# Attention step one product deeper, pointwise convolution in 32 bits, and the low half of x moved from GpSimd to VectorE

### Which function is being tuned?

```python
# token part, x: (16, 64, 2048)
h = conv1d(x, conv_in_w, stride=1, pad=3)                  # 7 taps, 64 -> 128 channels
h = gelu(groupnorm1(h, gn1_w, gn1_b))
h = conv1d(h, dw_w, stride=2, pad=2, groups=H) + dw_b      # depthwise, 5 taps
h = conv1d(h, pw_w)                                        # pointwise, 128 x 128
h = gelu(groupnorm1(h, gn2_w, gn2_b))                      # (16, 128, 1024)
# attention on _layernorm(h), 32 heads
q_c = rmsnorm(hidden @ w_qa, g_qa)                         # 384 wide
kv = hidden @ w_kva; k_c = rmsnorm(kv[..., :128], g_kva)   # 128 wide, and 64 for the rotary part
q = q_c @ w_qb; k_nope, v = split(k_c @ w_kvb)
attn = softmax((q_nope . k_nope + rope(q_rope) . rope(k_rope)) * scaling)
h = h + (attn @ v) @ w_o
# experts: top 2 of 8, rank 16
h = h + base_and_experts(_layernorm(h))
```

### What was edited?

Four things change. In the token stage the depthwise result and the pointwise weights stay in 32 bits: one product of 32 bits for each half of the columns instead of three of 16, no `dw_h` and `dw_l`. The five taps of VectorE stand in one block. `x_low` moves from GpSimd to VectorE, behind the latents' low halves. TensorE's order at the end of an iteration becomes project(1), turned latents, pointwise, turned keys, and ScalarE's order follows it. In attention the latent product of slot s moves into slot s + 1, behind its scores; the output product moves to the end of the slot, and SyncE turns the rotary part of slot s + 1 ahead of the probabilities of slot s.

```diff
@@ token stage, ScalarE
                 if isinstance(i, int) and i == 0:
-                    weights_high("pw")
+                    act.wait_ge(w_loaded["pw"], 16)
+                    act.activation(keep["pw"][:, :], raw["pw"], ACT.Copy, scale=GN_SCALE).then_inc(pw_scaled, 1)
...
+                if ok(0):
+                    copy_y1(i, p, 3)
+                if ok(AHEAD) and (not isinstance(i, int) or i != -1):
+                    x_high(i - AHEAD, p)
+                if ok(PROJ):
+
+                    b = i - PROJ
+                    act.wait_ge(proj_done, b + 1)
...
                 if ok(TAIL):
                     b = i - TAIL
                     act.wait_ge(kn_done, b + 1)
                     act.activation(keep["kc_h"][:, bass.ds(b * P, P)], k_n[:, :], ACT.Copy, scale=KC_S
                                    ).then_inc(kc_hi, 1)
-                if ok(0):
-                    copy_y1(i, p, 3)
...
-                if ok(MID):
-                    b = i - MID
-                    act.wait_ge(dw_step, b * DW_TAPS + DW_TAPS)
-                    need(act, pw_done, b * 2, 2 * B)
-                    act.activation(dw_h[:, :], dw[:, :], ACT.Copy, scale=DW_S).then_inc(dw_hi, 1)
-                if ok(AHEAD) and (not isinstance(i, int) or i != -1):
-                    x_high(i - AHEAD, p)
@@ token stage, GpSimd
-                if ok(AHEAD) and (not isinstance(i, int) or i >= 0):
-                    x_low(i - AHEAD, p)
@@ token stage, VectorE
+            def x_low(b, p):
+                dve.wait_ge(x_hi, b + 1)
+                dve.tensor_tensor(x_l[p][:, :], x_f[:, :], x_h[p][:, :], ALU.subtract).then_inc(x_lo, 1)
...
                 if ok(MID):
-                    tap(i - MID, 0)
-                    tap(i - MID, 1)
+                    for k in range(DW_TAPS):
+                        tap(i - MID, k)
                 if ok(0):
                     stats1(i, p, 2)
                 if ok(TAIL):
                     latent_norms(i - TAIL)
-                if ok(MID):
-                    tap(i - MID, 2)
...
-                if ok(MID):
-                    tap(i - MID, 3)
-                    tap(i - MID, 4)
...
-                if ok(MID):
-                    b = i - MID
-                    dve.wait_ge(dw_hi, b + 1)
-                    need(dve, pw_done, b * 2, 2 * B)
-                    low(dw_l[:, :], dw[:, :], DW_S, dw_h[:, :], dw_lo)
+                if ok(AHEAD) and (not isinstance(i, int) or i >= 0):
+                    x_low(i - AHEAD, p)
@@ token stage, TensorE
             def pointwise(b):
-                pe.wait_ge(dw_lo, b + 1)
+                pe.wait_ge(dw_step, b * DW_TAPS + DW_TAPS)
                 need(pe, gelu2_done, b * 2, 2 * B)
                 for hf in range(2):
-                    sl = slice(hf * CHUNK, (hf + 1) * CHUNK)
-                    pe.matmul(pw_ps[hf][:, :], keep["pw_h"][:, :], dw_h[:, sl], start=True, stop=False)
-                    pe.matmul(pw_ps[hf][:, :], keep["pw_l"][:, :], dw_h[:, sl], start=False, stop=False)
-                    pe.matmul(pw_ps[hf][:, :], keep["pw_h"][:, :], dw_l[:, sl], start=False, stop=True
-                              ).then_inc(pw_done, 1)
+                    pe.matmul(pw_ps[hf][:, :], keep["pw"][:, :], dw[:, hf * CHUNK:(hf + 1) * CHUNK],
+                              start=True, stop=True).then_inc(pw_done, 1)
...
                 if ok(0):
                     conv(i, p, 3)
+                if ok(PROJ):
+                    project(i - PROJ, 1)
                 if ok(TAIL):
...
-                if ok(PROJ):
-                    project(i - PROJ, 1)
+                if ok(MID):
+                    pointwise(i - MID)
                 if ok(TAIL):
                     b = i - TAIL
                     pe.wait_ge(kr_step, b * 5 + 5)
                     pe.wait_ge(t1_lo, b * 2 + 2)
                     pe.transpose(turn_ps[:, 0:P], kr2[:, :], ident).then_inc(tail2_done, 1)
-                if ok(MID):
-                    pointwise(i - MID)
@@ attention, SyncE
             turn_rope(0)
+            turn_rope(1)
             turn_prob(0)
-            with sp.Fori(1, ROUNDS * QUAD) as s:
-                turn_rope(s)
+            with sp.Fori(1, ROUNDS * QUAD - 1) as s:
+                turn_rope(s + 1)
                 turn_prob(s)
+            turn_prob(ROUNDS * QUAD - 1)
@@ attention, ScalarE
                 for j in range(QUAD):
                     s = now.slot + j
+                    if before or j:
+                        latent_high(now.slot + (j - 1), not before and j == 1)
...
-                    act.wait_ge(av_done, s + 1)
-                    if before or j:
-                        act.wait_ge(out_done, s * 2)
-                    high(ot_h[:, :, :].rearrange("p h n -> p (h n)"), av_ps[:, :], O_S / (PR_S * KC_S), o_hi)
@@ attention, VectorE
                     dve.tensor_scalar(nmx[:, :], mx[:, :], -EXP_SCALE, None, ALU.mult).then_inc(max_step, 1)
+                    if behind[0]:
+                        latent_low(now.slot + (j - 1))
                     if after or j < QUAD - 1:
                         rotate(s + 1)
...
                     low(p_l, prob[:, :, :].rearrange("p h n -> p (h n)"), PR_S, p_h, p_lo)
-                    if behind[0]:
-                        add_out(*behind, 0)
-                        add_out(*behind, 1)
                     if after:
                         query_low(after, j)
...
+                    if behind[0]:
+                        add_out(*behind, 0)
+                        add_out(*behind, 1)
@@ attention, TensorE
                 for j in range(QUAD):
-                    s = now.slot + j
+                    behind = (now, j - 1) if j else (before, QUAD - 1)
                     scores(now, j, operands)
-                    if after or j < QUAD - 1:
-                        if j < QUAD - 1:
-                            rope(now, j + 1)
-                        else:
-                            rope(after, 0)
-                    if before or j:
-                        if j:
-                            outputs(now, j - 1)
-                        else:
-                            outputs(before, QUAD - 1)
+                    if behind[0]:
+                        latents(*behind)
+                    if j < QUAD - 1:
+                        rope(now, j + 1)
+                    elif after:
+                        rope(after, 0)
                     if after:
                         queries(after, j)
+                    if more and j:
+                        products(now.t + HEADS, now.parity, j - 1, prod_ps, (now.t + HEADS) * 3 + (j - 1))
+                    if behind[0]:
+                        outputs(*behind)
                     if j < QUAD - 1:
                         operands = score_operands(now, j + 1)
```

More of the change, by code:

```diff
@@ L50 @@
 CW_S = 2.0**12
-DW_S, PW_S = 2.0**5, 2.0**7
 LN_S, AW_S = 2.0**8, 2.0**8
@@ L60 @@
 GN_SCALE = CW_S
-assert GN_SCALE == DW_S * PW_S
 assert QP_S * KC_S == KR_S * QRO_S
@@ L141, in token_phase @@
         dw = sb("dw", [P, D])
-        dw_h, dw_l = sb("dw_h", [P, D], F16), sb("dw_l", [P, D], F16)
         hid = sb("hid", [P, D])
@@ L164, in token_phase @@
         w_loaded = {n: sem(f"{n}_loaded") for n in ("wc", "pw", "wqk", "consts", "params", "gains")}
-        w_hi, w_lo = {n: sem(f"{n}_hi") for n in raw}, {n: sem(f"{n}_lo") for n in raw}
+        w_hi, w_lo = {n: sem(f"{n}_hi") for n in ("wc", "wqk")}, {n: sem(f"{n}_lo") for n in ("wc", "wqk")}
         quarter = KT * (QR + KVR + RD) // 4
@@ L168, in token_phase @@
         (pool_passed, dve_passed, zeroed, zeroed_x, x_loaded, x_hi, x_lo, conv_done, y1_copied, bn1_done,
-         st1_ready, st2_ready, stat_done, s_copied, gn_step, gelu1_done, dw_step, dw_hi, dw_lo, pw_done,
+         st1_ready, st2_ready, stat_done, s_copied, gn_step, gelu1_done, dw_step, pw_scaled, pw_done,
          bn2_done, gelu2_done, bn3_step, ln_step, hid_done, ht_done, ht_hi, ht_lo, proj_done, ss_done,
@@ L173, in token_phase @@
              "pool_passed dve_passed zeroed zeroed_x x_loaded x_hi x_lo conv_done y1_copied bn1_done "
-             "st1_ready st2_ready stat_done s_copied gn_step gelu1_done dw_step dw_hi dw_lo pw_done "
+             "st1_ready st2_ready stat_done s_copied gn_step gelu1_done dw_step pw_scaled pw_done "
              "bn2_done gelu2_done bn3_step ln_step hid_done ht_done ht_hi ht_lo proj_done ss_done "
@@ L229, in _ @@
         def _(act):
-            scales = {"wc": CW_S, "pw": PW_S, "wqk": AW_S}
+            scales = {"wc": CW_S, "wqk": AW_S}
             def weights_high(n, at=slice(None)):
@@ L283, in body @@
                                        ACT.Gelu, bias=c12[:, 3:4], scale=c12[:, 2:3]).then_inc(gelu2_done, 1)
+                if ok(0):
[5 more added lines that the diff above has]
+                    act.wait_ge(proj_done, b + 1)
+                    need(act, rms_step, b * RMS_STEPS, B * RMS_STEPS)
+                    need(act, ss_done, b * 2, 2 * B)
```

(91 more changed lines are left out.)

### Where does the old version spend its time?

How to read it: one execution, slowest core, us unless ns; L and a number is a source line. 1 busy time by engine, 2 the same in 40 slices (tenths; PEclk the granted TensorE clock), 3 DMA queues, 4 the chain that set the end, 5 groups by cost and what they waited for, 6 DMA issues and landing times. The chain is left out here.

```text
span 2148.6 us, 42567 instructions
## 1 busy us (share of the span) xinstructions
PE 1956.3 (91%) x11826; PEld 1066.0 (50%) x11826; DVE 1344.1 (63%) x2822; ACT 792.8 (37%) x2067; POOL 315.4 (15%) x612
## 2 busy tenths in 40 slices
PE   4688888866999999999999999999999999949999
PEld 1344444443555555555555555555555555525554
DVE  3666666654666666666666666666666666655664
ACT  3344444433333333333333333333333333332221
POOL 2355555430000000000000000000000000023332
PEclk8888888978999999999999999999999999979999
DMA  4111111102222222222222222222222121142332
GB/s 136 40 40 39 39 39 39 36 1 81 55 56 55 72 54 53 53 72 54 54 53 71 55 52 54 72 54 54 54 72 54 38 38 37 38 137 70 79 86 70
DMA packets 250560, 123.82 MB, mean 58 GB/s; under 512 B 240272, under 2 KB 240528, under 8 KB 248336
## 3 DMA queue, kind: packets, MB, share of 16 engines
q1 hardware_dynamic: 246192, 94.71, 20.2%
q10 hardware_dynamic: 4320, 28.51, 3.8%
HBM read 56.07 MB, written 8.39 MB: 30 GB/s over the span
## 5 line engine op out<-in xcount | busy, mean ns | idle before, releaser
L1101 PE MATMUL out_ps<-m_h,ot_h 128*128 (+1 forms) x1024 | 389.7, 381 | 8.1 <-issue 3.2
L1102 PE MATMUL out_ps<-m_l,ot_h 128*128 (+1 forms) x1024 | 388.9, 380 | 0.0
L1103 PE MATMUL out_ps<-m_h,ot_l 128*128 (+1 forms) x1024 | 388.8, 380 | 0.0
L882 ACT ACTIVATE prob<-s_ps,nmx 128x128 f32<-128x128 f32 x512 | 181.3, 366 | 234.6 <-DVE nmx L975 234.6
L826 ACT ACTIVATE qp_h<-qp_ps 128x512 f16<-128x512 f32 (+1 forms) x126 | 75.2, 597 | 481.0 <-PE qp_ps L1036 481.0
L955 DVE SCALAR_TENSOR_TENSOR resid<-out_ps,resid 128x512 f32 (+1 forms) x256 | 176.2, 688 | 83.6 <-PE out_ps L1103 83.6
L905 DVE SCALAR_TENSOR_TENSOR qp_l<-qp_ps,qp_h 128x512 f16<-128x512 f32 (+1 forms) x126 | 87.2, 692 | 225.6 <-ACT qp_h L826 225.6
L1291 POOL MEMSET fpower<- 128x1 f32 x1 | 0.1, 99 | 1421.1 <-POOLq L739 1421.1
L1101 PEld LDWEIGHTS out_ps<-m_h,ot_h 128*128 128x128 f16 x1024 | 100.2, 98 | 137.6 <-issue 25.4
L1103 PEld LDWEIGHTS out_ps<-m_h,ot_l 128*128 128x128 f16 x1024 | 100.4, 98 | 113.8 <-issue 0.9
L1102 PEld LDWEIGHTS out_ps<-m_l,ot_h 128*128 128x128 f16 x1024 | 100.1, 98 | 106.4 <-issue 0.8
(11 more groups left out here) (246 smaller groups left out, 4130.1 us busy)
## 6 DMA issues: line engine op xcount, KB each, us to landing
wide<-heads_in ACTq DMA_DIRECT2D x30, 928.0 KB, 4.6
wide<-x_in SPq DMA_DIRECT2D x32, 512.0 KB, 6.2
tower_out<-result SPq DMA_DIRECT2D x16, 512.0 KB, 2.6
stage<-wb_in SPq DMA_DIRECT2D x8, 512.0 KB, 8.2
resid<-wqk_in SPq DMA_DIRECT2D x1, 2304.0 KB, 10.8
zt<-z SPq DMA_TRANSPOSE x128, 2.4
turned<-halves SPq DMA_TRANSPOSE x128, 3.1
wide<-heads_in SPq DMA_DIRECT2D x2, 928.0 KB, 4.6
```

Of the source, the lines that this page charges most:

```text
L882: act.activation(prob[:, h, :], s_ps[:, h * P:(h + 1) * P], ACT.Exp, bias=nmx[:, h:h + 1], scale=EXP_SCALE, accum_out=rsum[:, h:h + 1]).th ...
L1101: pe.matmul(out_ps[hf][:, :], ot_h[:, h, :], m_h[:, at], start=h == 0, stop=False)
L1102: pe.matmul(out_ps[hf][:, :], ot_h[:, h, :], m_l[:, at], start=False, stop=False)
L1103: last = pe.matmul(out_ps[hf][:, :], ot_l[:, h, :], m_h[:, at], start=False, stop=h == HEADS - 1)
```

### How fast was the old version?

| | |
|---|---|
| time, median of 3 runs | 2148.81 us (2148.19 to 2150.49) |
| profiled execution, its own time | 2150.39 us |
| its span | 2148.6 us |
| granted TensorE clock, mean over the span | 0.958 |
| TensorE busy | 1956.3 us (91%) |
| VectorE busy | 1344.1 us (63%) |
| ScalarE busy | 792.8 us (37%) |
| GpSimd busy | 315.4 us (15%) |
| 100 to 400 us (token stage): TensorE busy, clock | 252 of 300 us, 0.88 |
| 700 to 1700 us (attention): TensorE busy, clock | 986.5 of 1000 us, 1.00 |

### Faster or slower?

Run time stayed within half a per cent, down by 0.16%.

The kernel after takes 2146.78 us (median of 17 runs), the kernel before 2149.69 us (17 runs): a ratio of 0.9984, 95% interval 0.9977 to 0.9991, so 3.4 us less (the medians differ by 2.9 us). The forecast was 2134 us, 15 us less. The profiled execution took 2143.68 us with a span of 2141.9 us.

What follows compares the result with a forecast made beforehand. Token stage bounded by its loop through VectorE and GpSimd, with TensorE's 48 us of waits not all recoverable; attention by TensorE, 98.7% busy. Gains of 8 + 7 = 15 us gave 2134 us, range 2112 to 2150.

Steps and rivals of the forecast that it cites:

- attention gains 7 us: Attention stage: removable TensorE idle time and a deeper step, less VectorE's new work, taken as 7 us gained.
- a wait of 5.7 us in 1000: Attention: TensorE's idle time before the latent product, taken as removable, about 8 us over the stage's 1330 us.
- 3 us for the last rounds: Attention: some 3 us more of removable TensorE idle time, where the last rounds wait longer.
- VectorE's new work ahead of the rotation takes back 0.7 us of the slack: Attention: the transposed probabilities get one more score product of time, of which VectorE's work takes back about 0.7 us.
- the 48 us of TensorE's waits: Token stage: waits for latents' low halves, 34.3 us, and depthwise low half, 13.7 us; not expected back in full.
- 0.5 us for each iteration, 8 us in all: Token stage: a period shorter by 0.5 us over 16 iterations, 8 us gained.
- 2.3 us of slack: Token stage: slack before the change in the loop through VectorE's statistics, GpSimd's chain and TensorE's next statistics product, about 2.3 us.
- 2.6 us: Token stage: time added to that loop by VectorE doing taps 3 and 4 before the layer norm statistics.
- up to 2.5 us more: Token stage: further time added to that loop by x on VectorE, where it is not hidden.
- The pointwise product was expected to cost about the same as before: Token stage: 32-bit product at 592 ns a pass, two passes, about as much as three 16-bit passes at the lower clock.
- GpSimd gets back about 2 us: Token stage: GpSimd regains about 2 us, since its small links ran beside the taps before.

### Why the gain came out at a fifth of the forecast

**The main cause.** The attention change, made to let the transposed probabilities come a slot later, lengthened the first slot of each of 26 rounds (a slot is four heads of one sequence, a round four slots) from 10.49 to 11.82 us, where it was to shorten it. With the new token stage and the old attention stage the kernel took 2138.3 us, with both new stages 2146.8 us: the attention change as made costs 8.4 us (3.6 us of it between the first and the last scores of the traces). Two things fill that slot. ScalarE issues the load of the next head's weights (928 KB) earlier, into the two DMA transposes, which in the rounds looked at land after 6.0 to 6.1 and 5.3 to 5.5 us, where their medians are 2.4 and 3.0 us. And TensorE's sequencer works out the offsets of the next round between the short rotary product and the queries, where nothing is queued that covers it: the queries start 2.01 us after the rotary product, 0.98 us in the other slots, and the profile shows 0.8 us of this as idle time called "issue". Half of it goes with the late transposes. With the load held back until the transposes have landed the kernel took 2107.3 us, with the offsets worked out at the start of the round 2133.7 us, with both 2094.9 us, and the slot then lasted 9.87 us.

**Step: attention gains 7 us. Wrong in sign, and in size for what the idea is worth.** Nothing in the sum asked when ScalarE would now reach its load, though the change moves away the work at the end of the round that had kept it back: before, ScalarE split the latents there and issued the load 0.3 to 0.5 us after the first score product of the next round, after, 4.2 to 4.6 us ahead of it, in all 26 rounds. Nothing asked either what covers the sequencer's register operations: before, they lay behind an output product of 5.2 us, after, behind a rotary product of 1.0 us. And the idle time that could be removed was read from the wait rows alone. A TensorE of 98.7% busy and a wait of 5.7 us in 1000 gave 8 us, and 3 us for the last rounds; the repaired kernel shows 43 us (2138.3 to 2094.9), and the last five rounds alone gave 13.3 us even without the repairs. Their waits for the probabilities summed to 11.9 us before, and the stage, counted as 1330 us, runs from the first scores at 518 us to the last output product at 1911 us. The four slots of a round took 43.1 us before and 42.0 us repaired, 30 us in 26 rounds, and the last five rounds and the first give the rest. Each matmul is recorded as 380 ns and starts 216 ns after the one ahead, so a gap of up to 0.16 us between products does not show as idle time, and a larger one shows that much too short. The time of a slot in which TensorE has no wait (9.87 us without a weight product, 10.53 or 10.73 us with one) is the better measure.

**Step: VectorE's new work ahead of the rotation takes back 0.7 us of the slack. Harmless.** With the two repairs one wait of 0.4 us for the transposes is left between 700 and 1700 us.

**Step: the token stage does not get the 48 us of TensorE's waits back, since a loop through VectorE, GpSimd and ScalarE closes it. Right.** The two waits fell to 7.5 us, and 40.4 us of waiting for the statistics came up in ten iterations. The old waits were where the loop's slack was spent, not what set its length: without them a full iteration is no shorter.

**Step: 0.5 us for each iteration, 8 us in all. The sum was near by luck (11.6 us measured, interval 8.4 to 15.5), the terms were not.** The 0.5 us did not follow from the terms named for it: 2.3 us of slack and 2 us back, against 2.6 us and up to 2.5 us more, leave anything from 1.7 us to spare to 0.8 us too much. A full iteration did not get shorter: 27.26 us before at a granted clock of 0.87 to 0.88, 27.49 us after at 0.93 to 0.94. The gain is in the first iterations, which have no latents in them yet: the second copy of the statistics came at 61.23 instead of 66.69 us, and the next two intervals fell from 23.87 and 23.54 to 21.52 and 21.38 us, the second of them at a clock of 1.00 instead of 0.93. With x subtracted on GpSimd the second copy came at 65.59 us, so most of the first 5.5 us goes with that move; what gives the rest was not tested, nor were the 32 bits and TensorE's new order alone. The pointwise product was expected to cost about the same as before. It takes 1.9 us for a sequence at a clock of 1.00, against 2.7 us at 0.50 with six products of 16 bits.

**Step: GpSimd gets back about 2 us, since its links (the small operations of its chains) no longer run beside the taps. Right, but given back at once.** Three links of the layer norm chain fell from 1023, 1482 and 1084 ns to 231, 572 and 232 ns; the third had run beside VectorE's subtraction for the low half of the depthwise result. A fourth rose from 192 to 2022 ns, because the subtraction of x, now on VectorE, runs beside it. The prediction counted the 2.3 us of that subtraction only as VectorE's own time. With the subtraction back on GpSimd, where it takes 3.9 us and TensorE has no wait for it between 100 and 400 us, the link took 190 ns, an iteration 25.82 us, and the kernel 2131.8 us, 15 us less than the change as made. With the taps apart again, and x still on VectorE, the kernel took 2139.3 us, 7 us less. Its iterations lasted 25.8 to 26.5 us where the granted clock was 0.95 to 1.00 and 27.1 to 27.9 us at 0.87 to 0.91, so the block of taps and the clock are not told apart there.

The Trainium skill, SBUF — State Buffer, section "SBUF: two separate sides", says that GpSimd and VectorE share a pair of ports that is locked for a whole instruction, also by a VectorE operation with two SBUF inputs when the GpSimd operation reads SBUF, and that the other side then blocks fully. By that rule the trace agrees: the subtraction and the link each read two tiles from SBUF, and the link lasts 2022 ns against 190. The Trainium skill, Perfetto Trace Analysis, section "GPSIMD Engine Instruction", warns that a recorded GpSimd span can mislead, and prefers the spacing of starts. Here the starts agree with the span: 262.24 us for the link and 264.44 us for the one after it.

### What carries over to other kernels?

When a wait is moved off the end of an engine's step, list what that engine does next and when it will now do it. Here a load of 928 KB slid forward into two small transposes with a deadline, and one wait on their landing brought 39 us. Put the register work of a round where a long product is queued, and take the idle time of a busy TensorE from the spacing of starts against the slot without delays, not from its busy share. Work that is moved from GpSimd to VectorE to relieve GpSimd can still hold up GpSimd's small operations; look at which of them run beside it. Compare iterations at the same granted clock before a difference is put down to an order of operations.

### What was not expected of the hardware?

A transpose by DMA that takes 2.4 us alone took 6.1 us with a load of 928 KB issued 0.62 us behind it on another queue, while that load took 5.2 us instead of a median of 4.6 us: here the small transfer lost most. Register operations of TensorE's sequencer took up to 0.24 us each. Three long ones (93, 210 and 240 ns) with shorter ones beside them, behind a product of 1.0 us, stood where the next product started 1.03 us later than in the other slots; worked out while products of 5.2 us were queued, they left no "issue" time once the load no longer held the transposes back. An operation of GpSimd on a single column, started 0.32 us after VectorE's subtraction, ended at 264.26 us and the subtraction at 264.21 us: 2022 ns, where it takes 190 ns alone. Others took 2218 ns beside the subtraction and 1482 ns beside a tap, 232 and 572 ns alone.
